# LSTM and GRU in one kernel: ScalarE's order in a step, the order of the first loads, and the last step's output sum

### Which function is being tuned?

```python
# x: (32, 32, 128) = (batch, time, feature), cond: (32, 128); all f32
def lstm_step(h, c, x_t):                    # h starts at cond, c at 0
    a = x_t @ Wx + b + h @ Wh                # 4 gates of 128: i, f, o, g
    c = sigmoid(f) * c + sigmoid(i) * tanh(g)
    return sigmoid(o) * tanh(c), c
def gru_step(G, x_t):                        # G starts at 0; cond @ C* + b* are constants
    z = sigmoid(x_t @ W_z + G @ U_z + cond @ C_z + b_z)
    r = sigmoid(x_t @ W_r + G @ U_r + cond @ C_r + b_r)
    hh = tanh(x_t @ W + (r * G) @ U + cond @ C + b_h)
    return (1 - z) * G + z * hh
x = x + lstm(x)                              # over 32 time steps
y = x + gru(x)                               # over 32 time steps
```

### What was edited?

In a slot ScalarE takes th (the tanh of the LSTM's cell) ahead of tz, and VectorE takes H ahead of An. The An product of r moves from the end of slot t - 1 into slot t, behind the LSTM's gates and ahead of r's x part. In the last slot hh's sum lies in an LSTM bank that is no longer used, so its product waits for RH alone; G(31) is not formed, and the last 32 rows of y take An times -identity/2 and Pz times identity. Wx is the second load of SyncE's queue (before, the third of ScalarE's), ahead of Wh; x1 goes behind the three C, and b ahead of cond. x0 is transposed ahead of cond. Of the second block of x, two transposes go in slot 8 and two in slot 9, where all four were in slot 8.

```diff
         def hh_cols(g):
+            if g == T - 1:
+                return lstm_ps[0][:, 0:N]
             return hz_ps[g // 2 % 2][:, g % 2 * 2 * N:g % 2 * 2 * N + N]
...
         def _(sp):
             sp.dma_start(x0_rows[:, :], x_groups[0]).then_inc(x0_in, 16)
+            sp.dma_start(Wx_sb[:, :], Wx).then_inc(wx_in, 16)
             sp.dma_start(Wh_sb[:, :], Wh).then_inc(wh_in, 16)
-            sp.dma_start(x1_rows[:, :], x_groups[1]).then_inc(x1_in, 16)
             for j, w in enumerate((C_r, C_z, C)):
                 sp.dma_start(gC[:, j, :], w).then_inc(gc_in, 16)
+            sp.dma_start(x1_rows[:, :], x_groups[1]).then_inc(x1_in, 16)
...
+            pool.wait_ge(ident_ready, 1)
+            nc.gpsimd.tensor_scalar(ident_neg[:, :], ident[:, :], -0.5, None, ALU.mult).then_inc(ident_neg_ready, 1)
...
         def _(act):
-            act.dma_start(cond_rows[:, :], cond).then_inc(cond_in, 16)
             act.dma_start(b_cols[:, :], b.rearrange("(g d) -> d g", g=NG),
                           allow_slow_non_contiguous=True).then_inc(b_in, 16)
-            act.dma_start(Wx_sb[:, :], Wx).then_inc(wx_in, 16)
+            act.dma_start(cond_rows[:, :], cond).then_inc(cond_in, 16)
...
+                if t < T:
+                    act.wait_ge(c_ready, t + 2)
+                    nc.scalar.activation(th[:, t % 2, :], gates[:, (t + 1) % 2, L:L + N], ACT.Tanh,
+                                         scale=0.5).then_inc(th_ready, 1)
                 if g >= 1:
                     act.wait_ge(z_pre, g + 1)
                     nc.scalar.activation(tz[:, g % 2, :], z_cols(g), ACT.Tanh, scale=0.25).then_inc(z_ready, 1)
                 if t < T:
-                    act.wait_ge(c_ready, t + 2)
-                    nc.scalar.activation(th[:, t % 2, :], gates[:, (t + 1) % 2, L:L + N], ACT.Tanh,
-                                         scale=0.5).then_inc(th_ready, 1)
...
+                if t == T - 2:
+                    nc.scalar.copy(hh_cols(T - 1), V_hz[:, 0, 0, :]).then_inc(last_seeded, 1)
...
-                if g >= 1:
-                    dve.wait_ge(z_ready, g + 1)
-                    stt(An[:, gb_, :], tz[:, gb_, :], -1.0, g_cols(g - 1), ALU.add, ALU.mult).then_inc(an_ready, 1)
                 if t < T:
                     dve.wait_ge(th_ready, t + 1)
                     stt(H[:, hc:hc + N], gate_o[:, b_, :], 1.0, th[:, b_, :],
                         ALU.add, ALU.mult).then_inc(h_ready, 1)
+                if g >= 1:
+                    dve.wait_ge(z_ready, g + 1)
+                    stt(An[:, gb_, :], tz[:, gb_, :], -1.0, g_cols(g - 1), ALU.add, ALU.mult).then_inc(an_ready, 1)
...
+                if 0 <= g < T - 1:
                     dve.wait_ge(pz_ready, g + 1)
                     stt(g_cols(g), An[:, gb_, :], -0.5, Pz[:, gb_, :], ALU.mult, ALU.add).then_inc(g_ready, 1)
...
-                    pe.wait_ge(x1_ready, g + 1)
                     if g % 2 == 0:
                         pe.wait_ge(r_seeded, g // 2 + 1)
+                    if g >= 2:
+                        pe.wait_ge(an_ready, g)
+                        mm(r_cols(g), gU_r_neg[:, :], An[:, (g - 1) % 2, :])
+                    pe.wait_ge(x1_ready, g + 1)
                     gru_x(g, 0)
...
                 if t == 2 * TG:
                     pe.wait_ge(x2_late, 2)
-                    x_transpose(1, (0, 1, 2, 3)).then_inc(xT_ready, 1)
+                    x_transpose(1, (0, 1))
+                if t == 2 * TG + 1:
+                    x_transpose(1, (2, 3)).then_inc(xT_ready, 1)
...
                     pe.wait_ge(rh_ready, g)
-                    pe.wait_ge(z_ready, g + 1)
+                    if g < T - 1:
+                        pe.wait_ge(z_ready, g + 1)
                     mm(hh_cols(g), gU_half[:, :], RH[:, g % 2, :]).then_inc(hh_pre, 1)
-                if 1 <= g < T - 1:
-                    pe.wait_ge(an_ready, g + 1)
-                    mm(r_cols(g + 1), gU_r_neg[:, :], An[:, g % 2, :])
-
+
+                if t == T:
+                    gc = (Q - 1) % 4 * TG * N
+                    for c in (0, STRIP):
+                        m = min(STRIP, P - N - c)
+                        nc.tensor.matmul(y_ps[c:c + m, 0:P], G[:, gc + c:gc + c + m], ident[:, :], start=False,
+                                         stop=False, skip_group_check=True)
+                    pe.wait_ge(ident_neg_ready, 1)
+                    pe.wait_ge(an_ready, T)
+                    y_last(An[:, g % 2, :], ident_neg[:, :])
                 if t >= T - 1:
                     fill(t, 2)
...
+            def y_last(part, coefficient):
+
+                return nc.tensor.matmul(y_ps[P - N:P, 0:P], part, coefficient, start=False, stop=False,
+                                        skip_group_check=True)
+
             run_slots(slot)
-            y_g(Q - 1)
+            pe.wait_ge(pz_ready, T)
+            y_last(Pz[:, (T - 1) % 2, :], ident[:, :]).then_inc(yT_ready, 1)
```

More of the change, by code:

```diff
@@ L57, in lstm_then_gru_residual @@
         ident = sb("ident", [P, P])
+        ident_neg = sb("ident_neg", [P, P])
         x0_rows = sb("x0_rows", [P, D])
@@ L129, in lstm_then_gru_residual @@
         ident_ready = sem("ident_ready")
+        ident_neg_ready = sem("ident_neg_ready")
         warm_zero = sem("warm_zero")
@@ L169, in lstm_then_gru_residual @@
         hz_seeded = sem("hz_seeded")
+        last_seeded = sem("last_seeded")
         x1_ready = sem("x1_ready")
@@ L219, in lstm_then_gru_residual @@
                      TG + 2: (3, as_groups(X2_EVEN[:, 2:4, :]), xT_groups[:, 2:4]),
-                     2 * TG: (4, as_groups(X2_ODD[:, 1:2, :])[:, 0], xT_groups[:, 1]),
-                     2 * TG + 1: (4, as_groups(X2_ODD[:, 2:4, :]), xT_groups[:, 2:4])}
+                     2 * TG + 1: (4, as_groups(X2_ODD[:, 1:2, :])[:, 0], xT_groups[:, 1]),
+                     2 * TG + 2: (4, as_groups(X2_ODD[:, 2:4, :]), xT_groups[:, 2:4])}
         X2_FIRST_USE = {2: 1, 3: 3, 4: 2, 5: 4, 6: 2, 7: 4}
@@ L314, in seed_r @@
                                ).then_inc(r_seeded, 1)
+            act.wait_ge(xT_ready, 1)
+            nc.scalar.mul(X2[:, 0:P], x0T_ps[:, 0:P], 2.0).then_inc(x2_ready, 1)
+            nc.scalar.mul(X4[:, :], x0T_ps[:, 0:P], 4.0).then_inc(x4_ready, 1)
             act.wait_ge(condT_ps_ready, 1)
@@ L320, in _ @@
             nc.scalar.copy(condT[:, :], cond_ps[:, 0:N]).then_inc(condT_ready, 1)
-            act.wait_ge(xT_ready, 1)
-            nc.scalar.mul(X2[:, 0:P], x0T_ps[:, 0:P], 2.0).then_inc(x2_ready, 1)
-            nc.scalar.mul(X4[:, :], x0T_ps[:, 0:P], 4.0).then_inc(x4_ready, 1)
             def slot(t):
@@ L558, in _ @@
             keep_busy(r_ps[1], 2)
-            pe.wait_ge(cond_in, 16)
-            pe.wait_ge(ident_ready, 1)
-            mm_first(cond_ps[:, 0:N], cond_rows[:, :], ident[0:N, 0:N]).then_inc(condT_ps_ready, 1)
             keep_busy(r_ps[1], 1)
             pe.wait_ge(x0_in, 16)
+            pe.wait_ge(ident_ready, 1)
             mm_first(x0T_ps[:, 0:P], x0_rows[:, :], ident[:, :]).then_inc(xT_ready, 1)
-            keep_busy(r_ps[1], 2).then_inc(opened, 1)
+            keep_busy(r_ps[1], 1)
+            pe.wait_ge(cond_in, 16)
+            mm_first(cond_ps[:, 0:N], cond_rows[:, :], ident[0:N, 0:N]).then_inc(condT_ps_ready, 1)
+            keep_busy(r_ps[1], 1).then_inc(opened, 1)
             pe.wait_ge(first_seeded, NG + 1)
@@ L646, in slot @@
                         pe.wait_ge(hh_ready, g)
+                    if g == T - 1:
+                        pe.wait_ge(last_seeded, 1)
                     hh_x = gru_x(g, 2)
```

### Where does the old version spend its time?

One profiled execution on the slowest core, in us unless ns is written; L12 is line 12 of the kernel. 1 busy time (PEld: TensorE's weight loads), 2 busy tenths in 40 slices (PEclk: granted clock), 3 DMA queues, 4 the chain that ended last, 5 costly groups with the idle time before them and its releaser, 6 DMA issues.

```text
span 73.8 us, 4031 instructions
## 1 busy us (share of the span) xinstructions
PE 65.5 (89%) x1662; PEld 56.8 (77%) x1662; DVE 44.1 (60%) x251; ACT 44.1 (60%) x245; POOL 13.1 (18%) x46
## 2 busy tenths in 40 slices
PE   5985897999999799999999999999999999779720
PEld 2335797988998799999999999889988998777310
DVE  1053657667776786676677667666766676666410
ACT  0750765687758775787578757875787575754300
POOL 4859110111111111111111111111111111111000
PEclk9999999999999999999999999999999999999995
DMA  0397720000000000001001100100010001000001
GB/s 5 71 328 205 264 107 0 0 9 4 13 0 0 9 0 9 0 0 44 0 0 44 36 9 0 42 11 0 9 34 11 0 0 35 9 0 9 19 16 36
DMA packets 3626, 2.56 MB, mean 35 GB/s; under 512 B 873, under 2 KB 3209, under 8 KB 3609
## 3 DMA queue, kind: packets, MB, share of 16 engines
q1 hardware_dynamic: 2760, 1.97, 8.8%
q10 hardware_dynamic: 720, 0.28, 1.4%
q0 software_dynamic: 128, 0.07, 0.3%
HBM read 1.79 MB, written 0.52 MB: 31 GB/s over the span
## 4 chain that ended last, share of the span: by engine, by line
PE 79%; DMA 6%; ACT 4%; issue 3%; DVE 2%; ACTq 1%
PE hz_ps L500 26%; PE lstm_ps L500 24%; PE r_ps L500 16%; PE o_ps L500 7%; DMA Wx_sb<-in_L_cond_Wx_dram 6%; ACT tz L351 3%; PE y_ps L500 2%; PE y_ps L515 2%; PE y_ps L507 1%; ACTq L289 1%; ACTq L288 1%; DVE y_rows L489 0%; ACT gates L330 0%; ACT th L355 0%; DVE vu L394 0%
## 5 line engine op out<-in xcount | busy, mean ns | idle before, releaser
L280 POOL TENSOR_TENSOR X<-X,H 128x32 f32<-128x32 f32 x32 | 8.1, 254 | 52.2 <-DVE H L394 52.2
L500 PE MATMUL hz_ps<-X,gW 128*64 128x32 f32 x256 | 13.0, 223 | 0.0
L500 PE MATMUL lstm_ps<-H,Wh_sb 128*64 128x32 f32 x248 | 12.6, 223 | 0.2 <-DVE H L394 0.2
L372 ACT ACTIVATE hh<-hz_ps 128x32 f32<-128x32 f32 x32 | 6.3, 197 | 10.7 <-PE hz_ps L500 10.7
L500 PEld LDWEIGHTS hz_ps<-RH,gU_half 128*64 128x64 f32 x124 | 7.0, 135 | 7.2 <-DVE RH L394 4.8
L394 DVE SCALAR_TENSOR_TENSOR Pz<-tz,hh 128x32 f32<-128x32 f32 x32 | 6.1, 192 | 10.7 <-ACT hh L372 10.6
L500 PE MATMUL hz_ps<-RH,gU_half 128*64 128x32 f32 x124 | 9.6, 226 | 2.6 <-ACT tz L351 1.5
L330 ACT ACTIVATE gates<-lstm_ps 128x96 f32<-128x96 f32 x32 | 8.0, 250 | 5.0 <-PE lstm_ps L500 4.8
L500 PEld LDWEIGHTS hz_ps<-X,gW 128*64 128x64 f32 x256 | 10.3, 138 | 0.0
L500 PEld LDWEIGHTS lstm_ps<-H,Wh_sb 128*64 128x64 f32 x248 | 9.8, 136 | 0.5 <-issue 0.5
L394 DVE SCALAR_TENSOR_TENSOR vu<-gates 128x64 f32<-128x64 f32 x32 | 7.2, 225 | 4.4 <-ACT gates L330 1.4
(11 more groups left out here) (89 smaller groups left out, 136.2 us busy)
## 6 DMA issues: line engine op xcount, KB each, us to landing
x_rows<-in_x_dram SPq DMA_DIRECT2D x1, 512.0 KB, 3.6
out_dram<-y_rows SPq DMA_DIRECT2D x8, 64.0 KB
Wh_sb<-in_L_cond_Wh_dram SPq DMA_DIRECT2D x1, 256.0 KB, 4.0
Wx_sb<-in_L_cond_Wx_dram ACTq DMA_DIRECT2D x1, 256.0 KB, 4.6
x_rows<-in_x_dram SPq DMA_DIRECT2D x2, 64.0 KB
gC<-in_L_cond_C_r_dram SPq DMA_DIRECT2D x1, 64.0 KB, 3.3
gC<-in_L_cond_C_z_dram SPq DMA_DIRECT2D x1, 64.0 KB, 3.1
gC<-in_L_cond_C_dram SPq DMA_DIRECT2D x1, 64.0 KB, 4.0
```

The source lines that it names most:

```text
L280: nc.gpsimd.tensor_tensor(X1[:, c:c + N], X2[:, g * N:(g + 1) * N], H[:, hc:hc + N], ALU.add).then_inc(x1_ready, 1)
L372: nc.scalar.activation(hh[:, g % 2, :], hh_cols(g), ACT.Tanh, scale=0.5).then_inc(hh_ready, 1)
L500: last = nc.tensor.matmul(out_[c:c + STRIP], lhsT[:, c:c + STRIP], rhs, start=False, stop=False, skip_group_check=True)
```

### How fast was the old version?

| | |
|---|---|
| time, median of 3 runs | 75.92 us (75.83 to 75.94) |
| the profiled execution | 75.68 us |
| its span in the trace | 73.8 us |
| TensorE clock granted, mean share of full speed | 0.99 |
| busy: PE, DVE, ACT | 89%, 60%, 60% |
| chain that ended last | PE 79%, DMA 6%, ACT 4%, issue 3%, DVE 2% |

### What was predicted before the run?

The prediction took two loops closing almost together, TensorE's through tz and the LSTM's own, to bound a slot of 1.88 us. 75.92 - 0.7 + 0.9 - 0.1 - 0.45 = 75.57, rounded down to 75.5 us, range 74.6 to 76.4.

### What happened to the run time?

Slower: a run takes 3.6% more time than it did.

The changed kernel takes 78.55 us (median of 4, 78.30 to 79.09) against 75.88 us before: a ratio of 1.036, 95% interval 1.031 to 1.042. The ratios leave out slow executions, three of six (80.19 to 80.51 us) of the kernel with the An product alone moved and two of four (75.95 and 77.42 us, for a reason that no trace shows) of the one without zero products, so for these two the ratio is given and not the median.

A forecast was written before the change was run, and what follows sets the result against it.

The forecast's parts named there:

- a gain of 0.7 us at the head: Head, where TensorE stands 1.0 us until Wx lands: Wx some 0.8 us sooner as SyncE's second load, 0.7 us gained.
- a loss of 0.9 us in the middle: Middle slots: a net 0.03 us per slot the wrong way over 29 slots, a loss of 0.9 us.
- 0.1 us from the split transposes: Slot with four transposes: splitting them gives back about 0.1 us, since that slot was that much longer.
- 0.45 us at the end: Last slot: product of RH free of tz and G(31) left out, 0.45 us gained.
- the price of a slot: Middle slot: product of RH 0.15 to 0.18 us later, An product's 0.13 us out of the way; net loss 0.02 to 0.05 us.
- The two gains named: End: product of RH starts some 0.2 us sooner; without G(31) one VectorE operation of about 0.22 us leaves the way.
- may hold it a little: End: the two fills behind the new An product may hold the way to the last y product a little; no size given.

### Why was the prediction wrong: a ring through hh that it left out?

The prediction said 75.5 us, 0.4 us faster, from a gain of 0.7 us at the head, a loss of 0.9 us in the middle, 0.1 us from the split transposes and 0.45 us at the end. The kernel became 3.6% slower, 78.55 against 75.88 us. Times of parts below are read from the profiled executions; H(0) and H(31) are the starts of the LSTM's first and last state on VectorE.

**The main cause is the new order in the slot.** With tz ahead of th and the An product at the end of the slot again, and all else of the change kept, the kernel took 75.5 us and its slots 1.88 us. With the new order the 31 slots from H(0) to H(31) take 61.77 us and not 58.56; in the kernel before they took 58.74.

**The step that failed is the price of a slot: 0.9 us in all, where 3.03 us were measured.** The prediction followed tz: th first, tz 0.09 to 0.12 us behind it (the rows that it named give 0.10 and 0.12), then the product of RH, less the An product that no longer stands ahead of the next gates; 0.02 to 0.05 us a slot. This part was right as far as it went. A slot with nothing else in it takes 1.92 us, 0.04 more than before: tz starts 0.13 us behind th and the product of RH 0.33 us behind tz. It stopped at the product of RH, and what follows from that product was put at nothing. Behind that product come hh and then, on the same engine and ahead of the next gates, ScalarE's writes of the biases into PSUM. They used to be through in time; now hh starts 0.24 us after the next slot's first gate product where it started 0.07 us after it, for two reasons that both lie in the change: the product of RH is later, and the An product no longer gives the next gates 0.14 us of distance from it. So the gates start 0.66 to 0.74 us after their first product instead of 0.58, in the three slots of four that have such a write. The Trainium skill says in "PSUM — Partial Sum Buffer", section "Engine vs sequencer instructions", that ScalarE's queue is strictly first in, first out; the trace agrees: the gates, whose sum was complete, started right behind the write, 0.41 us after it began.

**What shows it.** With the bias writes moved from behind hh to behind the o gate's tanh, the changed kernel's slots fell by 1.47 us of the 3.03 lost, to 1.92 us, but for six slots; the kernel took 77.67 us. The kernel before, with the same move, did not gain (76.21 against 75.94 us): in the old order the writes were free. The six slots, with 2.04 to 2.05 us, have y_rows on VectorE, the copy of finished output out of PSUM; with Pz and G (the new GRU state) it follows hh, and it stands there ahead of vu, the first operation behind the gates. This part is read from the trace. The rest adds up, by arithmetic and not by a run: 29 slots at 0.04 make 1.16 us, six at 0.12 make 0.72, less 0.18 and 0.13 us that slots 2 and 9 gained, together 1.57 of the 1.56 us that remained.

**Both halves are worse alone.** With the An product alone moved, tz came 0.12 us later and held th: slots of 2.00 us, the time 4.3% up. With th and tz alone swapped, the An product came so late that it held the next gates: slots of 2.08 us, 7.9% up. In the old order of 1.88 us a slot little was free: the largest of ScalarE's writes began 0.42 us ahead of the gates, and where it holds them they start 0.41 us after it. Moving one operation ahead pushed another one into the way.

**The head: 0.7 us expected, 0.11 us measured.** Wx did come a microsecond earlier (the VectorE operation that waits for it starts at 5.18 us and not at 6.27), and Wh in time. But TensorE works through its own queue in order: behind the transpose of x0, which started at 4.44 us, stood a block of zero products (products with zeros that only keep the engine busy) from 4.93, the transpose of cond from 5.50 and a second block from 5.85, and Wx was taken up only at 6.27 us. Before, zero products stood inside the wait for Wx, which went on for 1.01 us behind them, and cost nothing. The prediction counted only the loads. The gain also differs between executions of the same head: with the old slot order H(0) came at 8.02 us, 0.44 us earlier than before, and with the bias writes moved at 8.64 us. The landing of x0 does not explain it, as x0's transpose started at 4.59 and 4.57 us in these two; the second block took 0.24 us in the first, 0.43 us in the other and 0.42 us in the changed kernel, at a shown granted clock of 1.0 (2.4 GHz) in all three. What sets that pace no run shows.

**The split transposes: 0.1 us expected.** The slot that had been 2.01 us is 1.88 us with the old order: 0.13 us, as predicted.

**The end: 0.45 us expected as a gain, 0.27 us lost.** The two gains named, 0.2 us and 0.22 us, make 0.42 us even with nothing taken off. In the last slot the product of RH starts 1.85 us after H(31), as before (1.86): what it gains by not waiting for tz is used up by the late hh of the slot before. Pz follows that hh, and r's product with Pz starts 1.02 us after H(31) where it started after 0.82, in both kernels 0.25 us behind Pz. With the old slot order this product starts after 0.82 us again and the product of RH after 1.65 us, the predicted 0.2 us sooner. And the last y product, though its operand Pz was done, waited for two blocks of zero products, 0.55 us; the prediction had said that they "may hold it a little" and took nothing off for them. Without the zero products at head and end and with the old slot order the kernel's ratio to the one before was 0.978 (74.14 us in the profiled execution); there the last y product starts 0.83 us after RH's, 0.22 us less than the 1.05 us before, which is about the VectorE operation that was saved.

### What carries over to other kernels?

When several engines' rings take the same time, price a reorder by following each moved result to its last reader, on through what stands behind that reader in the same engine's queue, until the ring closes; a chain cut off at the first product misses what queues behind it. In this kernel, operations that are off the path (bias writes, output copies, products that keep an engine busy) were free only in the gap in which they stood: when an input came earlier or a result later, they were on the path, so look at moving them together with it. A share of TensorE that falls in the chain, here from 79% to 64%, tells that the bound has gone to the other engines and the handovers between them.

### What did the runs show of the hardware that was not expected?

The changes of TensorE's strip from 64 to 32 columns and back, for the last rows of y, have gaps ahead of them. The weight loads in the changed kernel's last slot (PEld in the timeline; the bracket is the idle time before):

```profile
72.45 0.11 PEld L720 LDWEIGHTS y_ps<-ident,G 128*32 128x32 f32 x1 [0.17 <-issue]
...
72.79 0.14 PEld L512 LDWEIGHTS lstm_ps<-busy 128*64 128x64 bf16 x4 [0.20 <-issue]
...
73.34 0.14 PEld L741 LDWEIGHTS y_ps<-ident,Pz 128*32 128x32 f32 x2 [0.41 <-issue]
```

Each change of the strip's width has 0.17 to 0.41 us of idle weight loading ahead of it. The last one also has the zero products' streaming in it, so not all of its 0.41 us is the change; between zero products of one width at the head of the same trace the loads are idle for 0.25 us too. The Trainium skill says in "TensorEngine Tiling (Array Packing)", section "Key Properties", that a change of the tiling mode drains TensorE; the gaps of 0.17 and 0.20 us agree with that, but no run took the change of width away, so it is not shown to be their cause.
